# Two-layer group-norm and convolution kernel: where DVE waits for its own counted statistics in pass 1, and how pass 2 loads y

**Profiler page.** How to read it: one execution, slowest core, us unless ns; L and a number is a source line. 1 busy time by engine, 2 the same in 40 slices (tenths; PEclk the granted TensorE clock), 3 DMA queues, 4 the chain that set the end, 5 groups by cost and what they waited for, 6 DMA issues and landing times.

```text
span 4434.1 us, 74807 instructions
## 1 busy us (share of the span) xinstructions
PE 3679.0 (83%) x19916; PEld 2364.4 (53%) x20172; DVE 3992.7 (90%) x8598; ACT 3782.0 (85%) x5393; POOL 1469.1 (33%) x3476
## 2 busy tenths in 40 slices
PE   6999999999999997999999997666666666666665
PEld 5999999999999996444444443222222222222221
DVE  5999999999999998999999998998888888888887
ACT  7999999999999996777777776888887878887787
POOL 3888888888888887000000000000000000000000
PEclk9999999999999998999999999999999999999998
DMA  5999999999999998999999999899999999999999
GB/s 183 319 322 316 319 315 319 321 317 318 315 319 320 318 319 286 406 408 408 408 408 408 408 407 384 351 414 418 419 404 398 404 403 400 403 399 397 393 398 379
DMA packets 716806, 1612.56 MB, mean 364 GB/s; under 512 B 27762, under 2 KB 290674, under 8 KB 683954
## 3 DMA queue, kind: packets, MB, share of 16 engines
q1 hardware_dynamic: 716722, 1611.74, 98.0%
HBM read 940.55 MB, written 671.09 MB: 363 GB/s over the span
## 4 chain that ended last, share of the span: by engine, by line
PE 32%; issue 28%; SPq 26%; ACT 8%; DMA 4%; DVE 2%; POOL 0%; ACTq 0%; DVEq 0%; POOLq 0%
SPq L440 21%; PE psV L1079 18%; PE psT L1062 10%; PE psV L1076 3%; SPq L420 3%; ACT low L599 2%; DMA ring_y<-y_scratch 2%; ACT ring_x L691 2%; SPq L416 1%; ACT low L691 1%; DMA low<-y_scratch 1%; ACT low L605 1%; ACT late L685 1%; DVE psT L1002 1%; DVE ring_x L1028 0%
## 5 line engine op out<-in xcount | busy, mean ns | idle before, releaser
L1079 PE MATMUL psV<-W0T,low 128*128 128x128 f32 x8192 | 1080.4, 275 | 47.7 <-issue 33.7
L1079 PEld LDWEIGHTS psV<-W0T,low 128*128 128x128 f32 x8192 | 1077.1, 192 | 33.7
L1170 PE MATMUL psT<-late,early 128*128 128x512 f32 x1024 | 582.2, 702 | 346.6 <-ACT late L685 346.2
L795 DVE BATCH_NORM_STATS2 early<-low 128x6 f32<-128x128 f32 x4096 | 822.7, 274 | 0.0
L786 DVE SCALAR_TENSOR_TENSOR low<-psV,x_r,ring_x 128x1024 f32<-128x1024 f32 x512 | 657.3, 1284 | 118.4 <-DVE early L795 76.7
L1170 PE MATMUL psV<-late,early 128*128 128x512 f32 x1024 | 507.7, 618 | 216.6 <-ACT late L685 216.1
L879 DVE BATCH_NORM_STATS2 h_tup<-ring_x 128x6 f32<-128x512 uint16 x1024 | 630.8, 678 | 0.5
L498 POOL TENSOR_SCALAR ring_y<-low,u_r,u_nm 128x1024 f32<-128x1024 f32 x508 | 601.1, 1200 | 35.6 <-POOL gn L517 35.6
L1170 PEld LDWEIGHTS psT<-late,early 128*128 128x128 f32 x1024 | 200.7, 215 | 725.3 <-ACT late L685 570.5
L605 ACT ACTIVATE low<-ring_x,x_ms 128x1024 f32<-128x1024 f32 x512 | 585.4, 1143 | 0.0
L592 ACT ACTIVATE low<-psT 128x1024 f32<-128x1024 f32 x512 | 523.7, 1023 | 50.1 <-PE psT L1062 24.4
(11 more groups left out here) (165 smaller groups left out, 4670.0 us busy)
## 6 DMA issues: line engine op xcount, KB each, us to landing
ring_x<-in_x SPq DMA_DIRECT2D x128, 2048.0 KB, 8.7
y_scratch<-ring_y SPq DMA_DIRECT2D x128, 2048.0 KB, 13.1
ring_x<-y_scratch SPq DMA_DIRECT2D x512, 512.0 KB, 9.2
ring_y<-y_scratch SPq DMA_DIRECT2D x86, 2048.0 KB, 15.8
out<-ring_x SPq DMA_DIRECT2D x172, 1024.0 KB, 20.0
h_scratch<-ring_x SPq DMA_DIRECT2D x256, 512.0 KB, 10.8
low<-h_scratch SPq DMA_DIRECT2D x86, 1024.0 KB, 13.3
low<-y_scratch SPq DMA_DIRECT2D x42, 2048.0 KB, 16.1
```

The source lines that it names most:

```text
L795: last = dve.bn_stats(z_tup[:, s, j, 2 * r:2 * r + 2, :].rearrange("p h t -> p (h t)"), ring_z[:, c % 2, SL * j + 2 * S * r:SL * j + 2 * S ...
L1079: last = pe.matmul(psV[:, j % 2, P * r:P * (r + 1)], ring_gT[:, j, P * r:P * (r + 1)], W0T[:, :], start=False, stop=(r % 4 == 3))
L1170: last = pe.matmul(h_acc[m][:, BANK * e:BANK * (e + 1)], diag[:, 4 * (c % 4) + m, :], relu_slot(m)[:, BANK * e:BANK * (e + 1)], start=Fals ...
```

**Timings so far.**

| | before |
|---|---|
| median of 3 runs | 4423.68 us |
| profiled execution | 4435.89 us, of which 4434.1 us lie between its first and last instruction (the span) |
| busy share: PE, DVE, ACT, POOL | 83%, 90%, 85%, 33% |
| granted TensorE clock over the span | 0.972 |
| DMA moved | 1612.56 MB, 364 GB/s over the span |

**Task.**

```
# layer 0
z  = x + L0(_gn(x))                 # _gn: group norm, 32 groups of 16 channels
#   L0: a linear map over the last two axes (8 rows x 8), the same for every image and channel, plus a bias
# layer 1
y  = _gn(z)
h  = sign(batchnorm1(y))            # batch norm over all images and positions, per channel
h  = conv3x3(h, sign(w) * scale)    # 16 groups of 32 channels
h  = batchnorm2(h) + y
out = z + where(h > 0, h, a * h)    # a: a slope per channel
```

**Patch.** Two edits that don't touch each other.

In pass 1, DVE's wait for the counted statistics stands behind the eviction of slice k, where it stood ahead of it. The first of the eight bn_stats of slice k-1 is placed between that wait and the aggregate of slice k-2; the other seven follow the aggregate. No instruction that computes is added or taken away.

In pass 2, a unit of y, which was loaded by two DMAs of 512 KB in runs of 2 KB (one for each half `d` of a channel's 4 KB), is loaded by one DMA of 1 MB in runs of 4 KB. The place in SBUF and the bytes are the same; the semaphore is raised by 16 for a unit where it was raised by 32.

```
-    y_chan = y_dram.rearrange("b (v m k c d f) -> (b v) k d c m f", v=2, m=2, k=J, c=P, d=2)
+    y_chan = y_dram.rearrange("b (v m k c f) -> (b v) k c m f", v=2, m=2, k=J, c=P)
...
-                for d in range(2):
-                    sp.dma_start(y2_slot(s).rearrange("p (m d f) -> p m d f", m=2, d=2)[:, :, d],
-                                 row(y_chan[:, c % J, d], i + c // J)).then_inc(y2_loaded[s], 16)
+                sp.dma_start(y2_slot(s).rearrange("p (m f) -> p m f", m=2),
+                             row(y_chan[:, c % J], i + c // J)).then_inc(y2_loaded[s], 16)
...
-                act.wait_ge(y2_loaded[s], 32 * (i + c // SLOTS + 1))
+                act.wait_ge(y2_loaded[s], 16 * (i + c // SLOTS + 1))
...
-            def z_stat(i, c, j):
+            def z_stat(i, c, j, pairs=range(PAIRS)):
                 s = c % SLOTS
-                if j == 0 and from_round(i, c, SLOTS):
-                    dve.wait_ge(cell, CELLS * (SLOTS * i + c - 3))
-                dve.wait_ge(evicted, 4 * (SLOTS * i + c) + j + 1)
-                for r in range(PAIRS):
+                if pairs[0] == 0:
+                    if j == 0 and from_round(i, c, SLOTS):
+                        dve.wait_ge(cell, CELLS * (SLOTS * i + c - 3))
+                    dve.wait_ge(evicted, 4 * (SLOTS * i + c) + j + 1)
+                for r in pairs:
...
-                last.then_inc(z_counted, 1)
+                if pairs[-1] == PAIRS - 1:
+                    last.then_inc(z_counted, 1)
...
                     counted = j > 1 or from_round(i, c, 1)
+                    evict(i, c, j)
                     if counted:
                         dve.wait_ge(z_counted, 4 * b + j - 1)
-                    evict(i, c, j)
+                    if j > 0 or from_round(i, c, 1):
+                        z_stat(*slice_before(i, c, j, 1), range(1))
                     if counted:
                         z_aggregate(*slice_before(i, c, j, 2))
                     if j > 0 or from_round(i, c, 1):
-                        z_stat(*slice_before(i, c, j, 1))
+                        z_stat(*slice_before(i, c, j, 1), range(1, PAIRS))
```

**Outcome.** The kernel now needs 1.1% less time.

The changed kernel takes **4377.47 us** (median of 4 runs, 4365.34 to 4381.3) against 4424.04 us of the kernel before on the same chip (4 runs, 4421.92 to 4424.54): a ratio of 0.9894, 95% interval 0.988 to 0.9907, or 46.6 us less. Forecast were 4357 us and a range of 4328 to 4392. The profiled execution took 4378.27 us with a span of 4376.5.

The account below looks back on a forecast made before the run. DVE was taken to set pass 1's pace and DMA throughput pass 2's. Terms of -53.5 and -13.5 us make -67, from a median of 4423.7 to 4357 us; range 4328 to 4392.

Parts of the forecast that it names:

- Pass 1, -53.5: Pass 1: moving DVE's wait takes a tile from 13.17 us to ACT's 12.74, saving 53.5 us.
- D: Rival: pass 1's gap before evictions stays, keeping 0.18 of 0.21 us a slice; 4395 us in all, chance 0.11.
- The next floor: Pass 1: once DVE's gap is gone, ACT sets the pace at 12.74 us a tile.
- POOL's 12.45: Pass 1: POOL alone would need 12.45 us a tile, below ACT's 12.74.
- the DMA's 12.5: Pass 1: the DMA share of 0.95, taken at face value, needs 12.5 us a tile, below ACT's 12.74.
- Pass 2, -13.5: Pass 2: fewer packets through 4 KB runs take a unit from 3.86 to 3.80 us, saving 13.5 us over 240 units.
- The fit: Packet cost from two stretches taken as DMA-full: 3.4 ns a packet plus 0.0376 ns a byte; gives pass 2's saving.
- B: Rival: pass 2 stays at 408 GB/s, the load gains nothing; 4370 us in all, chance 0.25.
- C: Rival: pass 2 falls to DVE's 3.70 us a unit, store latency holding ACT; 4332 us in all, chance 0.07.
- E: Rival: 4 KB runs stall in pass 2, a unit takes 4.42 us; slower, 4506 us in all, chance 0.04.
- Pass 3, unchanged: Pass 3 isn't touched, keeps its length and only begins earlier; 0 us.
- two floors of pass 1 that interlock: Pass 1: two near bounds interlock; at 12.9 us a tile the gain falls from 53 to 33 us, 4377 us; counted with B.

Follow-up runs that it names:

- e10: Changed kernel with DVE's and ACT's pass 3 loops moved by met waits, and all eight statistics ahead of the aggregate in pass 1: 4340.25 us.
- e8: Kernel before with 80 met waits at the head of ACT's program, moving ACT's pass 3 loop by 40 instructions: 4393.05 us, ratio 0.9928.
- e9: Changed kernel with DVE's and ACT's pass 3 loops moved by met waits, and pass 2's y as two 512 KB loads in 4 KB runs: 4339.27 us.
- e5: Changed kernel with 160 met waits in DVE's idle head, moving DVE's pass 3 loop from 1150 to 1230: 4350.58 us, ratio 0.984.
- e6: Kernel before with 62 met waits in DVE's idle head, putting DVE's pass 3 loop at 1150 as in the changed kernel: 4447.91 us, ratio 1.0053.
- e3: Changed kernel with 80 met waits in DVE's idle head, moving DVE's pass 3 loop from 1150 to 1190: 4377.24 us, ratio 0.9906.
- e11: Changed kernel with 280 met waits for DVE (pass 3 loop at 1290) and ACT's pass 3 loop moved to 718: 4382.46 us, ratio 0.9904.

**Why the prediction was right, and where not.**

**Pass 1, -53.5: measured -54.5.** Each step held. Of the 0.21 us some 0.04 are the statistics' completion and 0.17 the chain of instructions behind the wait, as the times of the register instructions show (forecast 0.03 and 0.18). The register instructions now run while the statistics do, and the moved wait is hidden by the eviction: D is out, since the gap is gone and not shortened. The aggregate's spacing was 0.20 us, the end that I took; e10 shows that its place costs nothing. The next floor was ACT's, 12.73 us a tile by measurement and 12.74 by forecast, and it could be read beforehand from the stretch in which ACT was not held up. POOL's 12.45 and the DMA's 12.5 did not interlock with it.

**Pass 2, -13.5: measured -22.3.** Right mechanism, term too small. (The stretch took 1009.3 to 1012.0 us in the five traces with the old load and 987.6 to 992.7 in seven of the eight with runs of 4 KB, e10's 1000 being the eighth: a gain of 17 to 24 us.) The unit is 3.778 us, not 3.80: 0.081 against 0.056 us saved, in 240 units 19.4 us; the other 3 lie at the stage's ends. The fit took the fixed part of a packet from a stretch of pass 3 that may not have been full, as the prediction allowed for; e8 shows by its 413 GB/s against 404 that pass 3 as a whole was held up by more than packets. That this is why the term was small was not tried. At most 1 to 2.5 us belong to the number of transfers (e9), which the fit had left out. B, a rate that stays at 408, is out: 416. The Trainium skill's 408.7 GB/s for rows of 4 KiB (DMA: Bandwidth & Descriptors, iDMA fabric) is therefore no bound for this mix of loads and stores. C is out too: ACT's wait for the store is still there. E is out: no run with 4-KB loads shows a lower rate.

**Pass 3, unchanged: measured +19.2, and 24 to 27 by e5 and e6.** This step failed: "Pass 3 isn't touched; it begins earlier by what the first two gain." Its instructions are the same and their number is, but not their place. 31 waiting instructions ahead of the loop moved it to where each of its 8 laps starts with a fetch. The forecast was 4357 us; with this one effect taken away (e5) the changed kernel takes 4350.58, with 4357 inside its interval (0.9823 to 0.9857, or 4346 to 4361 us).

The time lies outside the forecast's own stretch of 4345 to 4368, and the range held it because it reached to cases with other causes. That is luck of the sum: two terms erred in opposite directions, and none of the rivals had this mechanism. That the prediction names 4377 for two floors of pass 1 that interlock is chance too, since pass 1 did what was forecast. Yet the kernel before had the mechanism in plain sight, on ACT. Its 84 us of "issue" waits in pass 3 and 48 instruction packets in 1400 us were in the trace, and I had looked at no wait of that stage, since the diff left it alone.

**What to carry to other kernels.**

A wait that an engine has for its own latest result belongs behind an independent instruction; what that gains is then set by the next engine, and its pace can be read where the first one did not hold it up. An edit that adds instructions, and be they only waits, moves all code behind it: of a hardware loop that can come to lie in four pieces of 128 instructions (here loops of 324 and 319), compare the "issue" waits at the first instruction of a lap and the packets of the instruction queue before and after, also in stages that the diff leaves alone. Where both are high, some dozens of met waits in an idle head move the loop; here this brought 24 to 27 us on DVE and 18 to 31 on ACT, as much as either part of the change. On ACT it was seen only with DVE's loop in a good place, and too small a shift, or one to the next bad place, brings nothing (e3, e11).

**What the hardware showed that I had not expected.**

- Where a loop of 324 (DVE) or 319 (ACT) instructions starts decides whether it is fetched again in each lap: on DVE 1119, 1134, 1230 and 1250 are good, 1150, 1190 and 1290 bad; on ACT 718 is good, 678 bad. The fetches at a lap's head stall DVE for 4.5 to 5.6 us in the mean (35.7 and 45.1 us in 8), while the DMA engines are full.
- Runs of 4 KB in place of 2 KB for two thirds of the bytes raised the rate of pass 2 from 408 to 416 GB/s, with one load a unit and with two (e9).
- A DMA share of 1.02 is no proof that transfers set a stage: pass 3 stood at it with 395 GB/s (e11) and with 413 (e8).
- Two waits on constants go into one instruction of DVE or ACT: 80 of them made 40 instructions, 31 made 15.
